# The network's second product in its first of four steps: sums of weighed rows in place of a product on TensorE, with new orders and banks

## The chip, the cores and the metric

The kernel runs on the 8 cores of one Trainium2 chip. Each core computes 256 of the 2,048 output rows; nothing is exchanged between cores. The metric is the device time of the slowest core in microseconds (us).

## The reference, cut to what matters

Two branches of one normalised input are multiplied and added to the input. The left branch is sliding-window attention. The right branch is a small network that thinks about the last token of the sequence in four steps and then gates every row.

```
xn = layernorm(x)                                   # x: 2 x 1024 x 256
# attention: 16 heads, 4 key heads, head size 128, window of 64 back
q, k, v = xn @ Wq.T, xn @ Wk.T, xn @ Wv.T
q, k = rope(rms_norm(q)), rope(rms_norm(k))
s = softmax(mask(q @ k.T / sqrt(128))) @ v @ Wo.T
# network: one row of 256 per batch
thought = layer_norm(xn)[:, -1] @ agg_w + agg_b
for _ in range(4):
    t = gelu(layer_norm(thought) @ d1_w + d1_b)     # d1_w: 256 x 1024, the first product
    thought = thought + (t @ d2_w + d2_b)           # d2_w: 1024 x 256, the second product
broadcast = thought @ bc_w + bc_b
g = silu(layer_norm(xn + sigmoid(xn @ gate_w + gate_b) * broadcast))
out = x + s * g
```

## The kernel before, in words

Everything is fp32. A core holds its 256 rows as tiles 1 and 2 of 128 rows, and tile 0 with the 64 rows before them, whose keys and values its window needs. The attention runs in 8 steps, one for each tile and key head with its four query heads: steps 0 to 3 belong to tile 1, steps 4 to 7 to tile 2.

The program is a set of named units, such as `Q:5` or `exp:5`. Each engine carries its units out in the order of a hand-kept table (`PE_ORDER`, `ACT_ORDER`, `DVE_ORDER`, `POOL_ORDER`, `SP_ORDER`) and waits on semaphores for the units of other engines that it needs. An engine never passes over a unit that has to wait. The table `BANKS` says which PSUM bank a product lands in, and behind which earlier product; a product waits until the earlier one has been read. `K_SLOTS` to `CT_SLOTS` do the same for SBUF buffers.

A step of the attention goes like this. `Q` (L404) projects the queries. ScalarE sums their squares (`qsq`, L678). VectorE turns them by position (`qrot` L929, `qcos` L938, `qadd` L945). GpSimd finds the factor and applies it (`rq` L769, `qmul` L802). TensorE transposes the result (`T`, L488), and ScalarE copies it out (`qTe`, L690). `S` (L504) makes the scores, `msk` (L952) and `mx` (L957) mask them and find their maxima, `exp` (L698) exponentiates, `rinv` and `norm` (L1092, L813) normalise. `X` (L512) transposes the probabilities, `C` (L529) multiplies them with the values, `O` (L540) projects the context; the eight `O` add up in one bank for each tile. `K`, `V` and `G` are the projections of keys, values and gate; `kT` transposes keys. `K:0` (L414, L416) is that of the 64 old rows.

The network's four steps, k = 0 to 3, are spread through the same queues. A step is `mean:k+1`, `cen`, `var`, `fve`, `root`, `ft` (the layer norm), `d1:k` (L580, the first product, 16 matmuls), `zz:k` (L1104, L1105) and `gelu:k`. Then the second product, in one of two forms:

- For the steps in `SUMMED`, here 1, 2 and 3, it is a weighted sum of the eight blocks of `d2_w`'s rows, weighed by the columns of gelu's result. ScalarE weighs block 0 into PSUM (`seed`, L730), VectorE adds blocks 1 to 4 in four instructions, each waiting for the one before (`gs`, L1010), GpSimd weighs blocks 5 to 7 and adds two of them (`gp`, L820, L822). `sum:k` on TensorE (L609, 24 matmuls of 64 columns) adds up over partitions. `th:k` (L1020, L1021) transposes and adds.
- For step 0 it is a product on TensorE: `d2:0` (L597, 16 matmuls of 256 columns), `trow:0` on ScalarE (L715), `d2T:0` on TensorE (L587), and `th:0` as a reduction and an addition on VectorE (L1025, L1027).

After step 3 come `bcv`, `bc` (L617) and the gate's chain, `gu` to `gg`, and at the very end `so` (L1153), `fin` (L856 on GpSimd or L1053 on VectorE) and the store of each tile.

Of the kernel before, what the change touches and what calls it, by code (L numbers as in the profile page):

```python
# [63 lines left out]

DVE_ORDER = units("""
    stats:1 xn:1 stats:2 xn:2 wplus:0 xTe:2 cen:0 tab:0 stats:0 krot:1 fve:0 kcos:1 krot:2 ft:0 kadd:1 kcos:2
    aggv:0 xn:0 kadd:2 agg:0 tab:1 cen:1 qrot:0 qrot:4 fve:1 qcos:0 qcos:4 ft:1 qadd:4 tab:2 qrot:5 zz:0 qadd:0
    qcos:5 qrot:1 qadd:5 krot:0 qcos:1 kcos:0 qadd:1 qrot:3 kadd:0 qcos:3 msk:4 th:0 mx:4 qadd:3 cen:2 qrot:7
    msk:5 fve:2 mx:5 qcos:7 ft:2 gbias:1 rinv:4 qadd:7 qrot:2 qcos:2 zz:1 qadd:2 gbias:2 gs:1 qmul:3 msk:7 th:1
    rinv:5 mx:7 cen:3 qrot:6 fve:3 qcos:6 rinv:7 ft:3 cTe:4 msk:0 msk:1 zz:2 mx:1 mx:0 qadd:6 gs:2 msk:3 rinv:1  # L70
    mx:3 th:2 cTe:5 cen:4 msk:2 rinv:3 mx:2 fve:4 rinv:0 msk:6 ft:4 mx:6 pTe:3 rinv:2 zz:3 pTe:0 gs:3 cTe:1 th:3
    bcv:0 rinv:6 hb:0 gu:2 gy:2 gu:1 gst:2 gy:1 gst:1 gz:2 gz:1 gg:1 so:1 gg:2 so:2 fin:2
""")
# [34 lines left out]


K_SLOTS = [[1], [2, 0]]  # L110
T_SLOTS = [[5, 7], [0], [4, 1, 2], [3, 6]]
PROB_SLOTS = [[2], [5, 1, 0], [4, 7, 3, 6]]
PT_SLOTS = [[4, 0, 6], [5, 1, 3], [7, 2]]
CT_SLOTS = [[7, 2], [4, 5, 1], [6], [3, 0]]
# [1103 lines left out]
```

## Time and profile before

| | |
|---|---|
| median of 2 runs | 89.5 us (89.48 to 89.52) |
| profiled execution, its own time | 89.66 us |
| its span on the slowest core (core 5) | 87.9 us |
| spans of the 8 cores | 85.3 to 87.9 us |
| busy on core 5: TensorE, VectorE, ScalarE, GpSimd | 82.3, 66.6, 53.6, 48.2 us |

The span runs from the first to the last instruction of a core; the profiled execution's time is 1.8 us longer than the longest span. PE is TensorE's matmuls, PEld its weight loads, DVE is VectorE, ACT is ScalarE, POOL is GpSimd, SP the engine that issues transfers. "Idle before" in a row is the time in which the engine stood still before it, and behind the arrow is who ended it. The granted clock is the share of TensorE's 2.4 GHz that it was given.

### The profile page before, as it was taken

To read this page: it belongs to the slowest core of one execution; us is meant where nothing else is said; L and a number is where in the kernel's file an instruction comes from. 1 tells how busy PE (TensorE), PEld (TensorE's weight loads), DVE (VectorE), ACT (ScalarE), POOL (GpSimd) and SP (SyncE) were. 2 spreads that over 40 slices of the span, in tenths; PEclk is the share of its full clock that TensorE was granted. 3 is DMA by queue.
4 is the path that set the end of the run, shared out by engine and by line. 5 is a ranking of instruction groups with operands and counts; after the bars stand their busy time and mean duration, and the time that the engine had idled before them with its cause. 6 is when DMAs were issued, how large, how long until landed. Compare 5 with 4: busy or idle time off the path is not lost.

```text
span 87.9 us, 1703 instructions; the slowest of 8 cores (85.3 to 87.9 us)
## 1 busy us (share of the span) xinstructions
PE 82.3 (94%) x506; PEld 57.0 (65%) x506; DVE 66.6 (76%) x164; ACT 53.6 (61%) x201; POOL 48.2 (55%) x78
## 2 busy tenths in 40 slices
PE   5969989999999899999999999999999999999950
PEld 5865534446533544767565878797996878888830
DVE  1125209995879999999999999999868898499350
ACT  2310173301778588998969987998999399430500
POOL 4001857597166942995498866696265770434030
PEclk9999999988888889999999999999999999999999
DMA  1499899998999999500020000000000000000011
GB/s 28 72 184 284 226 340 405 360 320 220 224 346 371 228 298 342 177 12 0 0 60 0 7 0 0 0 0 7 0 4 0 0 0 11 0 0 0 0 57 62
DMA packets 4059, 10.21 MB, mean 116 GB/s; under 512 B 593, under 2 KB 1682, under 8 KB 3794
## 3 DMA queue, kind: packets, MB, share of 16 engines
q1 hardware_dynamic: 4048, 10.11, 38.8%
q8 instruction: 4, 0.07, 0.3%
q14 instruction: 5, 0.04, 0.2%
q10 hardware_dynamic: 2, 0.00, 0.0%
HBM read 9.45 MB, written 0.26 MB: 110 GB/s over the span
## 4 chain that ended last, share of the span: by engine, by line
PE 52%; DVE 24%; DMA 11%; issue 5%; ACT 3%; SPq 2%; DVEq 0%
PE bank L540 16%; PE bank L404 11%; DMA colv<-cols 11%; PE bank L529 7%; PE bank L504 5%; PE bank L512 4%; DVE bank L938 4%; DVE t L945 3%; DVE t L929 3%; PE net L580 2%; DVE bank L952 2%; PE bank L488 2%; DVE net L1010 2%; DVE tab L893 2%; DVE th L1027 1%
## 5 line engine op out<-in xcount | busy, mean ns | idle before, releaser
L678 ACT ACTIVATE junk<-bank 128x128 bf16<-128x128 f32 (+1 forms) x44 | 11.6, 286 | 8.3 <-PE bank L425 5.1
L404 PE MATMUL bank<-Wq,xT 128*128 128x512 f32 x32 | 16.3, 639 | 0.0
L540 PE MATMUL bank<-Wo,cT 128*128 128x256 f32 x64 | 14.8, 379 | 0.0
L540 PEld LDWEIGHTS bank<-Wo,cT 128*128 128x128 f32 x64 | 11.9, 190 | 1.5
L813 POOL TENSOR_TENSOR prob<-prob,rinv 128x512 f32<-128x512 f32 x8 | 8.3, 1040 | 7.1 <-DVE rinv L1092 7.0
L698 ACT ACTIVATE prob<-bank,nb 128x128 f32<-128x128 f32 x32 | 11.4, 379 | 1.3 <-DVE nb L957 1.2
L404 PEld LDWEIGHTS bank<-Wq,xT 128*128 128x128 f32 x32 | 6.0, 202 | 5.8 <-issue 5.8
L678 ACT ACTIVATION_READ_ACCUMULATOR junk<-bank 128x1 f32 (+1 forms) x44 | 9.5, 216 | 0.0
L802 POOL TENSOR_TENSOR t<-t,rq 128x512 f32<-128x512 f32 x7 | 7.3, 1042 | 3.9 <-DVE t L945 3.8
L504 PE MATMUL bank<-kTb,qT 128*128 128x128 f32 x64 | 8.7, 279 | 0.1
L769 POOL TENSOR_TENSOR rq<-sse,neghalf 128x4 f32<-128x4 f32 x8 | 8.3, 1041 | 0.6
L504 PEld LDWEIGHTS bank<-kTb,qT 128*128 128x128 f32 x64 | 7.9, 192 | 0.3 <-ACT qT L690 0.3
L938 DVE TENSOR_TENSOR bank<-bank,tab 128x512 f32<-128x512 f32 (+1 forms) x11 | 7.4, 688 | 0.0
L698 ACT ACTIVATION_READ_ACCUMULATOR prob<-bank,nb 128x1 f32 x32 | 6.9, 217 | 0.0
L690 ACT ACTIVATE cT<-bank 128x512 f32<-128x512 f32 x5 | 3.0, 596 | 5.0 <-PE bank L529 4.3
L952 DVE TENSOR_TENSOR bank<-bank,maskt 128x512 f32<-128x512 f32 x8 | 5.4, 691 | 0.7 <-PE bank L504 0.7
L690 ACT ACTIVATE xT<-bank 128x256 f32<-128x256 f32 (+1 forms) x2 | 0.7, 331 | 8.4 <-PE bank L468 8.4
L459 PE MATMUL net<-ones 128*128 128x128 f32 x18 | 4.6, 430 | 1.0 <-POOL ones L771 1.0
L945 DVE TENSOR_TENSOR t<-bank,t 128x512 f32<-128x512 f32 x8 | 5.4, 676 | 0.0
L957 DVE TENSOR_REDUCE nb<-bank 128x4 f32<-128x512 f32 x8 | 5.4, 680 | 0.0
L929 DVE TENSOR_TENSOR t<-bank,tab 128x512 f32<-128x512 f32 x8 | 5.3, 678 | 0.0
L871 DVE BATCH_NORM_STATS2 lst<-xt 128x6 f32<-128x256 f32 (+1 forms) x3 | 1.3, 422 | 5.3 <-DMA xt<-x 5.3
(134 smaller groups left out, 185.1 us busy)
## 6 DMA issues: line engine op xcount, KB each, us to landing
...
```

The source lines that it names most:

```text
L404: last = nc.tensor.matmul(dst, xT[:, n, c, :], w[:, c, :], start=(c == 0), stop=(c == DC - 1))
L504: last = nc.tensor.matmul(bank[:, 128 * c:128 * c + 128].rearrange("p (a c) -> p a c", a=2), qT[:, s, 128 * c:128 * c + 128], windows[u], ...
L540: last = nc.tensor.matmul(projected(n), cT[:, slot(CT_SLOTS, s), 128 * h:128 * h + 128], Wo[:, G * j + h, :], start=(s == first_of(n) and ...
L678: last = nc.scalar.activation(junk[rows_, at % 2, 128 * h:128 * h + 128], bank_of(of, i)[rows_, 128 * h:128 * h + 128], ACT.Square, accum_ ...
L698: last = nc.scalar.activation(prob[:, b, 128 * c:128 * c + 128], bank_of("S", s)[:, 128 * c:128 * c + 128], ACT.Exp, bias=nb[:, s, c:c + 1 ...
L769: return nc.gpsimd.tensor_tensor(dst, tmp, neghalf[0:p, 0:w], ALU.pow)
L802: nc.gpsimd.tensor_tensor(turned, turned, rq[:, s, :].unsqueeze(2).to_broadcast([128, G, DH]), ALU.mult).then_inc(po["qmul"], 1)
L813: nc.gpsimd.tensor_tensor(p3, p3, rinv[:, s, :].unsqueeze(2).to_broadcast([128, 4, 128]), ALU.mult).then_inc(po["norm"], 1)
L929: nc.vector.tensor_tensor(swapped[rows_].rearrange("p (h a d) -> p h a d", h=4, a=2), halves, sin.rearrange("p m (a d) -> p m a d", a=2) . ...
L938: nc.vector.tensor_tensor(four, four, tabs[0][which][rows_, n:n + 1, :].to_broadcast([rows_.stop, 4, DH]), ALU.mult).then_inc(dv[kind], 1)
L945: nc.vector.tensor_tensor(total[rows_], bank_of(of, i)[rows_, :], swapped[rows_], ALU.add).then_inc(dv[kind], 1)
L952: nc.vector.tensor_tensor(four, four, maskt[:, tile_of(s) - 1].unsqueeze(2).to_broadcast([128, 2, 2, 128]), ALU.add).then_inc(dv["msk"], 1)
```

## The change

`SUMMED` becomes (0, 1, 2, 3): step 0 takes the form of the other three. The units `d2:0`, `trow:0` and `d2T:0` go; `seed:0` on ScalarE, `gs:0` on VectorE, `gp:0` on GpSimd and `sum:0` on TensorE come. No other line of code changes, but all five orders, the banks and the buffer slots are written anew. With them some units change their engine: `qmul:3` goes from VectorE to GpSimd, `norm:6` and `qTe:7` go to VectorE, `cTe:4` and `cTe:5` go to ScalarE and `cTe:6` to VectorE, both `fin` are on VectorE. Tile 2 now ends before tile 1: TensorE's last units are `O:7 C:3 O:2 O:3` where they were `O:0 O:2 C:6 O:1 O:6`. The DMA queue of the inputs is unchanged.

```diff
-SUMMED = (1, 2, 3)
+SUMMED = (0, 1, 2, 3)
 PE_ORDER = units("""
-    aggm:0 xT:0 kT:1 mean:1 Q:1 var:1 K:0 d1:0 kT:2 T:4 d2:0 Q:3 Q:7 T:5 S:4 d2T:0 Q:2 mean:2 S:5 G:1 var:2 T:1
-    V:2 G:2 d1:1 kT:0 T:7 Q:6 X:4 S:7 T:0 sum:1 C:4 mean:3 T:3 S:0 var:3 T:2 S:1 X:5 d1:2 X:7 C:5 S:3 C:7 O:4
+    aggm:0 xT:0 Q:1 mean:1 K:0 kT:1 var:1 kT:2 V:1 d1:0 T:4 Q:6 T:5 S:4 G:1 sum:0 S:5 mean:2 Q:7 var:2 T:0 Q:2
+    Q:3 d1:1 kT:0 T:6 G:2 X:4 S:0 X:5 C:4 T:1 sum:1 S:6 mean:3 O:4 var:3 T:2 C:5 S:1 d1:2 T:7 S:2 X:0 S:7 T:3
...
 DVE_ORDER = units("""
+    qadd:5 qcos:1 qcos:0 zz:0 qadd:0 qadd:1 gs:0 krot:0 msk:4 th:0 mx:4 kcos:0 cen:2 qrot:6 msk:5 fve:2 kadd:0
...
 POOL_ORDER = units("""
+    lrs:2 lrs:1 kr:2 root:0 lrs:0 rq:4 kr:1 kmul:1 rq:5 kmul:2 qmul:4 root:1 rq:0 qmul:5 rq:1 gp:0 rq:6 qmul:0
```

TensorE's queue from the first product of step 0, before (`d1:0 kT:2 T:4 d2:0 Q:3 Q:7 T:5 S:4 d2T:0 Q:2 mean:2`):

```order
L580 MATMUL net<-d_s,ft 32x256 x8
L477 MATMUL bank<-identf,kt 128x128 x4
L488 MATMUL bank<-identf,t 128x128 x4
L597 MATMUL net<-d_s,hT 32x256 x8
L404 MATMUL bank<-Wq,xT 128x512 x4
L488 MATMUL bank<-identf,t 128x128 x4
L504 MATMUL bank<-kTb,qT 128x128 x4
L587 MATMUL net<-identf,rows_out 128x128 x2
L404 MATMUL bank<-Wq,xT 128x512 x2
L557 MATMUL net<-th,mean_w 128x2
```

And in the change, from the same first product (`V:1` ahead of it, then `d1:0 T:4 Q:6 T:5 S:4 G:1 sum:0 S:5 mean:2`):

```order
L404 MATMUL bank<-Wv,xT 128x512 x2
L580 MATMUL net<-d_s,ft 32x256 x8
L488 MATMUL bank<-identf,t 128x128 x4
L404 MATMUL bank<-Wq,xT 128x512 x2
L488 MATMUL bank<-identf,t 128x128 x4
L504 MATMUL bank<-kTb,qT 128x128 x4
L404 MATMUL bank<-Wg,xT 128x256 x2
L609 MATMUL net<-gs,ones 32x64 x4
L609 MATMUL net<-gp,ones 32x64 x8
L504 MATMUL bank<-kTb,qT 128x128 x4
L557 MATMUL net<-th,mean_w 128x2
```

The second product L597 and the transpose L587 are gone, L609 stands one query projection, two transposes, one set of scores and a gate projection behind L580, and one more set of scores stands between L609 and the mean L557. (The listing counts a matmul of the program once; the profile shows two for it.)

VectorE's queue around the network's `zz:0` (L1104, L1105), before:

```order
L929 TENSOR_TENSOR t<-bank,tab 128x512
L1104 STREAM_TRANSPOSE zt<-net 128x256
L1105 TENSOR_TENSOR zz<-zt,colv 128x8
L945 TENSOR_TENSOR t<-bank,t 128x512
L938 TENSOR_TENSOR bank<-bank,tab 128x512
```

And in the change, from `ft:1` (L992) to `th:0` (L1021):

```order
L992 SCALAR_TENSOR_TENSOR ft<-f_sc,frs,colv 128x2
L945 TENSOR_TENSOR t<-bank,t 128x512
L938 TENSOR_TENSOR bank<-bank,tab 128x512 x2
L1104 STREAM_TRANSPOSE zt<-net 128x256
L1105 TENSOR_TENSOR zz<-zt,colv 128x8
L945 TENSOR_TENSOR t<-bank,t 128x512 x2
L1010 SCALAR_TENSOR_TENSOR net<-d_s,gv,net 128x256 x3
L1010 SCALAR_TENSOR_TENSOR gs<-d_s,gv,net 128x256
L929 TENSOR_TENSOR kt<-bank,tab 64x512
L952 TENSOR_TENSOR bank<-bank,maskt 128x512
L1020 STREAM_TRANSPOSE zs<-net 128x64
L1021 TENSOR_TENSOR th<-zs,thb 128x2
```

Two additions of queries (L945) now stand between `zz:0` and the four weighings L1010, and one rotation and one mask between these and `th:0`.

## Rows read from the trace of the kernel before

**Rows 1.** The page: the busy time of each engine on core 5.

```profile
PE 82.3 (94%) x506; PEld 57.0 (65%) x506; DVE 66.6 (76%) x164; ACT 53.6 (61%) x201; POOL 48.2 (55%) x78
```

**Rows 2.** TensorE in order of time: start, length, idle before; its gaps after 6 us.

```profile
12.81 0.35 PE L557 MATMUL net<-colv,mean_w 128*128 128x2 f32 x2 [0.38 <-DMA colv<-cols]
...
29.81 1.26 PE L597 MATMUL net<-d_s,hT 128*32 128x256 f32 x16 [0.25 <-ACT hT L724]
...
81.17 3.62 PE L540 MATMUL bank<-Wo,cT 128*128 128x256 f32 x16
```

**Rows 3.** The same view: the products that go, the sum's form, each with its successor.

```profile
31.00 3.96 PE L404 MATMUL bank<-Wq,xT 128*128 128x512 f32 x8
...
36.13 0.38 PE L587 MATMUL net<-identf,rows_out 128*128 128x128 f32 x2
36.35 1.88 PE L404 MATMUL bank<-Wq,xT 128*128 128x512 f32 x4
...
49.40 0.32 PE L609 MATMUL net<-gs,ones 128*32 128x64 f32 x8
...
49.87 0.70 PE L529 MATMUL bank<-pT,Vb 128*128 128x256 f32 x2
```

**Rows 4.** VectorE, step 1: the four weighings and what follows them.

```profile
46.92 1.52 DVE L1010 SCALAR_TENSOR_TENSOR net<-d_s,gv,net 128x256 f32<-128x256 f32 x3
48.48 0.48 DVE L1010 SCALAR_TENSOR_TENSOR gs<-d_s,gv,net 128x256 f32<-128x256 f32 x1
48.87 0.69 DVE L1044 TENSOR_TENSOR t<-t,rq 128x512 f32<-128x512 f32 x1
```

**Rows 5.** GpSimd and ScalarE, all steps: busy, mean ns; their parts of a sum.

```profile
L820 POOL TENSOR_TENSOR gp<-d_s,gv 128x768 f32<-128x768 f32 x3 | 4.4, 1467 | 1.4 <-ACT gv L720 1.4
L822 POOL TENSOR_TENSOR gp<-gp 128x256 f32<-128x256 f32 x3 | 2.2, 726 | 0.2
L730 ACT ACTIVATE net<-d_s,gv 128x256 f32<-128x256 f32 x3 | 1.4, 475 | 0.1
```

**Rows 6.** Core 5: PE, PEld, DVE, ACT, POOL busy, granted clock, DMA share, GB/s.

```profile
22.00:30.00 8.00, 7.75 (x47) 3.77 (x49) 7.05 (x18) 5.55 (x29) 4.43 (x8) 0.81 0.99 300
30.00:37.00 7.00, 7.00 (x40) 3.91 (x33) 6.81 (x13) 6.34 (x31) 4.17 (x6) 0.93 0.84 277
37.00:50.00 13.00, 12.95 (x100) 8.29 (x99) 12.76 (x30) 11.70 (x43) 10.17 (x13) 1.00 0.06 15
```

**Rows 7.** TensorE in order of time, from `Q:1` to `kT:2`.

```profile
22.40 2.37 PE L404 MATMUL bank<-Wq,xT 128*128 128x512 f32 x4
24.59 0.31 PE L561 MATMUL net<-sq,mean_w 128*128 128x2 f32 x2
...
27.10 1.26 PE L580 MATMUL net<-d_s,ft 128*32 128x256 f32 x16
28.29 0.75 PE L477 MATMUL bank<-identf,kt 128*128 128x128 f32 x4
```

**Rows 8.** VectorE in order of time: `fve:1`, `tab:2`, and short additions of step 0.

```profile
24.94 0.22 DVE L980 TENSOR_SCALAR fve<-net 128x1 f32<-128x1 f32 x1 [0.56 <-PE net L561]
...
27.01 1.34 DVE L893 TENSOR_TENSOR tab<-rope_s,qk_w 64x128 f32<-64x128 f32 x2
...
29.35 0.17 DVE L1105 TENSOR_TENSOR zz<-zt,colv 128x8 f32<-128x8 f32 x1
...
37.12 1.03 DVE L1027 TENSOR_TENSOR th<-dsum,thb 128x2 f32<-128x2 f32 x1
```

**Rows 9.** TensorE on other cores: core 0 at `d2:0`, core 3 at `mean:2`.

```profile
27.59 1.07 PE L597 MATMUL net<-d_s,hT 128*32 128x256 f32 x16 [0.89 <-ACT hT L724]
...
37.10 0.38 PE L557 MATMUL net<-th,mean_w 128*128 128x2 f32 x2 [0.68 <-DVE th L1027]
```

**Rows 10.** GpSimd on core 5, in order of time, while `th:0` stood.

```profile
37.02 1.00 POOL L769 TENSOR_TENSOR kr<-kve,neghalf 64x4 f32<-64x4 f32 x1
```

**Rows 11.** Core 0 in a stretch, columns as in rows 6.

```profile
24.00:26.00 2.00, 2.00 (x24) 0.84 (x20) 2.00 (x5) 1.98 (x7) 1.05 (x2) 1.00 0.98 318
```

More of the change, by code:

```diff
@@ L50 @@
 PE_ORDER = units("""
-    warm:0 warm:1 warm:2 warm:3 xT:1 warm:4 rep:0 warm:5 Ka:1 xT:2 K:1 Ka:2 K:2 mean:0 Q:0 var:0 Q:4 V:1 Q:5
-    aggm:0 xT:0 kT:1 mean:1 Q:1 var:1 K:0 d1:0 kT:2 T:4 d2:0 Q:3 Q:7 T:5 S:4 d2T:0 Q:2 mean:2 S:5 G:1 var:2 T:1
-    V:2 G:2 d1:1 kT:0 T:7 Q:6 X:4 S:7 T:0 sum:1 C:4 mean:3 T:3 S:0 var:3 T:2 S:1 X:5 d1:2 X:7 C:5 S:3 C:7 O:4
-    sum:2 T:6 S:2 mean:4 X:1 O:5 var:4 S:6 X:3 C:1 d1:3 X:0 C:3 O:7 C:0 sum:3 X:2 O:3 bc:0 C:2 X:6 O:0 O:2 C:6
-    O:1 O:6
+    warm:0 warm:1 warm:2 warm:3 xT:1 warm:4 rep:0 warm:5 Ka:1 xT:2 K:1 Ka:2 K:2 mean:0 Q:4 var:0 Q:0 V:2 Q:5
@@ L56 @@
+    aggm:0 xT:0 Q:1 mean:1 K:0 kT:1 var:1 kT:2 V:1 d1:0 T:4 Q:6 T:5 S:4 G:1 sum:0 S:5 mean:2 Q:7 var:2 T:0 Q:2
+    Q:3 d1:1 kT:0 T:6 G:2 X:4 S:0 X:5 C:4 T:1 sum:1 S:6 mean:3 O:4 var:3 T:2 C:5 S:1 d1:2 T:7 S:2 X:0 S:7 T:3
+    O:5 sum:2 X:6 C:0 mean:4 C:6 S:3 var:4 X:1 O:6 d1:3 X:7 C:1 O:0 C:7 sum:3 X:2 O:1 bc:0 X:3 C:2 O:7 C:3 O:2
+    O:3
 """)
 ACT_ORDER = units("""
-    xTe:1 ksq:1 ksq:2 qsq:0 xTe:0 ve:1 qsq:4 qsq:1 qsq:5 gelu:0 kTe:1 ve:0 ksq:0 trow:0 kTe:2 qsq:3 qTe:4 qsq:7
-    qTe:5 rows:0 exp:4 qsq:2 exp:5 ve:2 gelu:1 seed:1 qTe:7 qTe:1 kTe:0 pTe:4 qsq:6 qTe:0 exp:7 qTe:3 qTe:2
@@ L61 @@
-    pTe:5 gelu:2 pTe:7 seed:2 exp:1 cTe:7 exp:3 qTe:6 exp:0 pTe:1 exp:2 gelu:3 seed:3 cTe:3 gate:1 gate:2 exp:6
-    pTe:2 cTe:0 cTe:2 pTe:6 cTe:6 silu:1 silu:2
+    xTe:1 ksq:2 ksq:1 qsq:4 qsq:0 ve:2 qsq:5 xTe:0 qsq:1 ksq:0 kTe:1 kTe:2 ve:1 gelu:0 seed:0 qTe:4 ve:0 qsq:6
+    qTe:5 exp:4 rows:0 qTe:0 qsq:7 exp:5 qsq:2 gelu:1 kTe:0 seed:1 qTe:6 pTe:4 qsq:3 cTe:4 pTe:5 qTe:1 exp:0
+    qTe:2 exp:6 cTe:5 gelu:2 seed:2 exp:1 pTe:0 gate:1 pTe:6 qTe:3 exp:7 exp:2 cTe:0 gelu:3 seed:3 exp:3 gate:2
+    cTe:7 pTe:2 cTe:2 pTe:3 cTe:3 silu:2 silu:1
@@ L63 @@
 """)
 DVE_ORDER = units("""
[L66 to L70, printed above, removed]
@@ L71 @@
-    mx:3 th:2 cTe:5 cen:4 msk:2 rinv:3 mx:2 fve:4 rinv:0 msk:6 ft:4 mx:6 pTe:3 rinv:2 zz:3 pTe:0 gs:3 cTe:1 th:3
-    bcv:0 rinv:6 hb:0 gu:2 gy:2 gu:1 gst:2 gy:1 gst:1 gz:2 gz:1 gg:1 so:1 gg:2 so:2 fin:2
+    stats:1 xn:1 stats:2 xn:2 wplus:0 xTe:2 cen:0 tab:0 tab:1 krot:1 fve:0 stats:0 krot:2 qrot:4 ft:0 xn:0
+    aggv:0 kcos:1 qcos:4 agg:0 kadd:1 kcos:2 qrot:5 qadd:4 kadd:2 cen:1 qrot:1 qrot:0 fve:1 tab:2 qcos:5 ft:1
+    qadd:5 qcos:1 qcos:0 zz:0 qadd:0 qadd:1 gs:0 krot:0 msk:4 th:0 mx:4 kcos:0 cen:2 qrot:6 msk:5 fve:2 kadd:0
@@ L73 @@
+    mx:5 qcos:6 ft:2 qadd:6 qrot:7 rinv:4 gbias:1 qcos:7 rinv:5 zz:1 qadd:7 qrot:2 gbias:2 gs:1 msk:0 qcos:2
+    th:1 qadd:2 mx:0 cen:3 msk:6 fve:3 mx:6 qrot:3 ft:3 rinv:0 qcos:3 msk:1 qadd:3 zz:2 qTe:7 mx:1 rinv:6 gs:2
+    norm:6 msk:7 th:2 msk:2 rinv:1 mx:7 cen:4 cTe:6 mx:2 fve:4 msk:3 ft:4 rinv:7 pTe:1 rinv:2 mx:3 zz:3 pTe:7
+    gs:3 cTe:1 rinv:3 th:3 bcv:0 hb:0 gu:2 gu:1 gy:2 gst:2 gy:1 gst:1 gz:2 gz:1 gg:2 so:2 gg:1 fin:2 so:1 fin:1
 """)
 POOL_ORDER = units("""
-    lrs:2 lrs:1 kr:1 kr:2 root:0 lrs:0 kmul:1 rq:0 kmul:2 rq:4 root:1 qmul:4 rq:5 rq:1 qmul:5 rq:3 qmul:1 kr:0
@@ L77 @@
-    qmul:0 rq:7 root:2 kmul:0 qmul:7 norm:4 gp:1 rq:2 qmul:2 norm:5 root:3 norm:7 rq:6 gp:2 qmul:6 norm:1 norm:3
-    root:4 norm:0 norm:2 gp:3 norm:6 grs:2 grs:1 fin:1
+    lrs:2 lrs:1 kr:2 root:0 lrs:0 rq:4 kr:1 kmul:1 rq:5 kmul:2 qmul:4 root:1 rq:0 qmul:5 rq:1 gp:0 rq:6 qmul:0
+    kr:0 root:2 kmul:0 qmul:1 qmul:6 norm:4 norm:5 gp:1 rq:2 rq:7 qmul:2 qmul:7 root:3 rq:3 norm:0 qmul:3 gp:2
+    norm:1 root:4 norm:7 norm:2 gp:3 norm:3 grs:2 grs:1
 """)
 SP_ORDER = units("""
-    vcopy:1 vcopy:2 store:1 store:2
+    vcopy:2 vcopy:1 store:2 store:1
@@ L86 @@
     """
-        K:2 Q:1 S:4 V:2 Q:6 O:4
+        Q:0 T:0 kT:0 S:0 S:1 C:6 X:2
     """,
     """
-        K:1 xT:0 K:0 Q:2 S:1 T:6 S:6
+        Q:1 S:4 Q:2 C:5 X:0 C:0 C:1 C:3
     """,
     """
-        xT:2 Q:5 Q:7 kT:0 C:4 C:5 X:3 C:0
+        K:1 K:0 Q:3 T:3 S:3 X:3
     """,
     """
-        V:1 kT:2 T:5 G:1 S:0 C:2
+        V:2 xT:0 V:1 T:4 G:1 G:2 X:5 O:4
     """,
     """
-        rep:0 Q:4 T:4 T:1 S:7 X:5 X:7 S:2 C:3 X:2 X:6 C:6
+        rep:0 K:2 kT:1 S:5 X:4 T:1 X:6 X:1 C:7 C:2
     """,
     """
-        xT:1 kT:1 Q:3 G:2 X:4 T:3 S:3 C:1 O:3
+        xT:2 Q:4 kT:2 Q:6 T:6 S:6 T:7 S:7 O:0
     """,
     """
-        Q:0 S:5 T:7 T:0 T:2 C:7 X:1 X:0
+        xT:1 Q:5 T:5 Q:7 C:4 T:2 S:2 X:7
     """,
 )]
[L110 to L114, printed above, removed]
+K_SLOTS = [[2, 0], [1]]
+T_SLOTS = [[5, 6], [0, 7], [4, 2, 3], [1]]
+PROB_SLOTS = [[1], [4, 0, 2], [5, 6, 7, 3]]
+PT_SLOTS = [[5, 0, 3], [1, 2], [4, 6, 7]]
+CT_SLOTS = [[0, 2], [4, 7], [5, 6, 1, 3]]
 def slot(table, i):
```

## The prediction

> **What bounds the kernel now.** I read the page first: TensorE is busy for 82.3 of 87.9 us, VectorE for 66.6, ScalarE and GpSimd for some 50 [rows 1]. A busy share alone doesn't say who sets the end, so I read TensorE in order of time. From 12.81 us, where it has waited for the `colv` transfer, to the end of its last group at 84.8 us it stands still once for more than 0.1 us: 0.25 us ahead of `d2:0`, for ScalarE's gelu [rows 2]. The reader is to see that TensorE's work between these two points, 72 us of it, is the time. An edit is worth what it takes out of TensorE's queue and the gaps that it closes, less the waits that it brings. What follows the last matmul (a product, an addition and the store of one tile) has the same form in both kernels, and costs the same.
>
> **What goes from TensorE.** `d2:0` stands from 29.81 us to 31.00, its successor's start [rows 2, 3]: 1.19 us. `d2T:0` stands from 36.13 to 36.35 [rows 3]: 0.22 us. The 0.25 us gap is there because `d2:0` follows gelu closely, and goes with it.
>
> **What comes to TensorE.** `sum:0`, in the form of `sum:1`, which stands from 49.40 to 49.87 [rows 3]: 0.47 us. The other units are the same in another order, and moving them doesn't change their sum. Net: 1.19 + 0.22 + 0.25 - 0.47 = 1.19 us less.
>
> **What comes to the others.** VectorE gets `gs:0`, like step 1's from 46.92 to 48.87: 1.95 us [rows 4]. GpSimd gets `gp:0`, 1.47 + 0.73 = 2.2 us, and ScalarE `seed:0`, 0.48 us, nearly what `trow:0` took [rows 5]. The units that change their engine are copies of 0.6 to 0.7 us and multiplications of 0.7 us (VectorE) or 1.0 us (GpSimd), and nearly cancel on each. The value copies, which SP now issues in the other order, need `ve:2` first, and that copy moves forward to a time when ScalarE is mostly idle; I cost them at nothing. All this is free as long as the result is there when TensorE asks. The cover: between 22 and 50 us GpSimd is idle for 3.6 + 2.8 + 2.8 us, so `gp:0` fits. VectorE is idle for only 0.95 + 0.19 + 0.24 = 1.4 us [rows 6], less than it gets. That is the tight cover; it is relieved by `qmul:3` (0.69 us, the last of [rows 4]), `cTe:4` and `cTe:5`, which leave VectorE in this stretch.
>
> **Is it there in time?** I walked the queues of core 5 from `Q:1` on with the trace's lengths, 0.6 us for a VectorE instruction of 512 columns.
> - `d1:0`: two units now stand ahead of it that stood behind, `kT:2`, under 0.6 us, and `V:1`, which has the shape of `Q:1`, 2.19 us at this clock. So it moves from 27.10 to some 29.8 us [rows 7]. `var:1` now comes after `K:0`, which fills 24.83 to 27.10, so at 26.9 us; `fve:1` comes 0.35 us after it [rows 7, 8]; then VectorE has `tab:2`, 1.3 us [rows 8], `qcos:5`, 0.6 us, and `ft:1`. It is through at 29.4 to 29.6 us. A tie with 0.3 us to spare, and none where TensorE's clock is higher: the wait is 0 to 0.5 us.
> - `sum:0` stands behind `T:4 Q:6 T:5 S:4 G:1`, 4.9 us of TensorE's work after `d1:0`. The chain beside it: what VectorE still has ahead of `zz:0` (0.5 us), `zz:0` (0.55), gelu and seed with their latencies (0.8), what is left of `qadd:1` (0.5), `gs:0` (1.95) and a latency of 0.1, 4.4 us in all. 0.5 us to spare. `gp:0` ends earlier still.
> - `mean:2` stands behind `sum:0` and `S:5`, 0.9 us more. VectorE has `krot:0` and `msk:4` ahead of `th:0`, 1.2 us that run from the end of `gs:0`, so the half microsecond of `sum:0` serves here again. The wait is 0 to 0.4 us.
> - From `d1:1` on the same turn has the 4 to 5 us that it has now in steps 1 to 3, and TensorE doesn't wait there now.
>
> The nearest rows where TensorE waited for this loop are 0.89 us at `d2:0` and 0.68 us at `mean:2`, on cores that started earlier and ended earlier than core 5 [rows 9]. They mark how dear a missed turn gets; the walk finds the new places looser. I take 0.1 us of new waits in all, nearer to the walk than to these rows, and keep 0 and 1.2 us as ends.
>
> **The sum** against the profiled execution: 89.66 - 1.19 + 0.1 = 88.57 us. The median of the runs shown is 0.16 us below that execution, so the forecast is 88.4 us.
>
> **What speaks against it.** `th:0` took 1.03 us where the like addition `zz:0` took 0.17 [rows 8], and it lasted about as long as a GpSimd instruction beside it, 37.02 to 38.02 us [rows 10]. Both additions read two operands from SBUF and lie on the chain to `sum:0` and `mean:2`. Each can be held by 1.03 - 0.17 = 0.86 us when GpSimd is at work, and GpSimd is given 2.2 us more. With some 0.4 us of it covered, up to 0.45 us of each reaches TensorE. The Trainium skill, "SBUF — State Buffer", Who interferes with whom, states as a rule that a VectorE instruction with two SBUF inputs contends with a GpSimd instruction that reads SBUF. By that rule the trace's one long addition is no accident, and the sum would go towards the second case below; without it, it stays at the forecast.
>
> **The rivals.**
> - *Forecast, 0.62.* TensorE stays almost gapless: 88.4 us, with waits of 0 to 0.5 us 88.3 to 88.8.
> - *The waits take the gain, 0.18.* `zz:0` and `th:0` are held by GpSimd and the tie at `d1:0` is lost: 0.45 + 0.45 + 0.3 = 1.2 us of idle time of TensorE at `sum:0`, `mean:2` and `d1:0`, so 89.5 us. For it: [rows 8 to 10]. Against it: the slack in the walk.
> - *The clock comes back early, 0.08.* Core 5 is granted 0.81 of 2.4 GHz from 22 to 30 us and 0.93 on the mean to 37 us [rows 6]; core 0 has 1.00 at 24 us [rows 11]. If core 5 had it from 24 us on, 6 x 0.19 + 7 x 0.07 = 1.6 us less: 86.8 us. Nothing in the change asks for it.
> - *The clock stays down, 0.06.* Four projections of 512 columns (`Q:6 Q:7 Q:2 Q:3`) now stand between 31 and 43 us. If 0.81 lasted to their end, 13 x 0.19 less the 0.5 us already paid, 2.0 us more: 90.4 us. Against it: core 0's clock is at 1.00 while TensorE is busy for all of the stretch [rows 11]. The Trainium skill, "TensorE: Matmul & The Clock Gate", states as a rule that a die goes to 13/16 of its clock once three of its cores run dense matmuls, and keeps it while that load lasts. By that rule the longer case would be the likely one; the trace agrees with the level and disagrees with the keeping.
> - *VectorE becomes the bound, slower, 0.06.* The place is between `d1:0` and `O:4`. VectorE gets 1.95 us; if what relieves it leaves too late to count and two held additions (1.7 us) and the tie (0.5 us) come on top, it is 4.2 us behind with about 0.9 us of slack at its `T` and `S` units. TensorE waits for 3.3 us and saves 1.2: 91.6 us. It decides as soon as `qadd` and `msk` come later than their `T` and `exp` need. Against it: TensorE waits for none of them after 31 us [rows 6], though VectorE is as full there.
>
> That the change doesn't do what it says can't be: the two products are gone from TensorE's queue.
>
> **How the numbers follow.** The predicted time is the forecast's, 88.4 us. The range holds it and the case of the waits, and leaves out both clock cases and the slow one: 87.7 to 89.7 us. Two per cent of 89.5 us is 1.8 us, about what a measurement of this kernel can tell from no change. Faster by more, under 87.7 us: the early clock and a tail of the forecast, 0.10. Slower by more, over 91.3 us: the last rival, 0.05. Within: 0.85.
>
> **What would show it.** Right: no rows of L597 and L587, TensorE's busy time down by about 0.9 us, no idle time over 0.3 us ahead of L580, L609 and L557, and some 1.1 us less from the start of `mean:0` to the end of the last L540 group. Wrong: idle time of TensorE at 29 us for "DVE ft", before L609 for "DVE gs" or "POOL gp", before L557 for "DVE th", or at L488 and L504, where VectorE would be late; or a clock under 1.00 past 34 us on core 5. The start counts too: core 5 is the slowest because its `colv` comes late, at 12.7 us, and another arrival would move the end one for one, without the change's doing.

## The result and the profile after

The changed kernel is a little slower. The ratio of its time to the kernel before is 1.0053, with an interval of 1.0027 to 1.008. The medians are 89.69 us in 43 runs and 89.32 us in 42 runs; they are of all runs, while a ratio, here and below, leaves out the slow ones, in which one die lagged at a lower clock or the time was over 1.5% above the fastest. By the ratio the kernel takes 0.5% more time where the prediction had 1.2% less; the time is just inside the range of 87.7 to 89.7 us, but on the other side of no change.

The profiled execution took 90.57 us. Its slowest core, core 5, was granted less clock than in the profile of before (0.949 on the mean), so I read core 7, which has the same mean clock as in the profile before, 0.967. On core 7 the stretch from the start of `mean:0` to the end of the last matmul took 71.65 us before and takes 72.73 us now. On core 4 it went from 72.27 to 72.53 us; the other cores lie between 71.1 and 72.2 us before and between 72.0 and 72.9 now. The start of a core varies by more than that, so all comparisons of stretches below count from `mean:0`.

The page of the changed kernel, core 5:

```profile
PE 81.3 (91%) x512; PEld 56.3 (63%) x512; DVE 70.7 (80%) x169; ACT 54.3 (61%) x201; POOL 48.8 (55%) x79
```

TensorE's busy time fell by 1.0 us against [rows 1], where the sum had 0.9. But 0.7 us of that lies ahead of `mean:0`, where nothing was changed, and only 0.3 us behind it (71.6 us listed as busy before, 71.3 now), so this row doesn't confirm the sum. VectorE's busy time rose by 4.1 us. `gs:0` is 1.95 us of that, a `fin` that moved to it 0.4 us; the other units that came to it and left it balance. What is left has to come from instructions that were there before, and became longer.

TensorE in order of time on core 7 (start, length, idle before and who ended it), from the first product of step 0 to the second wait:

```profile
28.34 1.26 PE L580 MATMUL net<-d_s,ft 128*32 128x256 f32 x16
29.53 0.75 PE L488 MATMUL bank<-identf,t 128*128 128x128 f32 x4
...
34.58 0.32 PE L609 MATMUL net<-gs,ones 128*32 128x64 f32 x8
34.72 0.41 PE L609 MATMUL net<-gp,ones 128*32 128x64 f32 x16
...
46.17 1.13 PE L504 MATMUL bank<-kTb,qT 128*128 128x128 f32 x8 [0.62 <-ACT kTb L690]
...
55.35 1.07 PE L580 MATMUL net<-d_s,ft 128*32 128x256 f32 x16 [0.21 <-DVE ft L992]
...
59.05 1.13 PE L504 MATMUL bank<-kTb,qT 128*128 128x128 f32 x8 [0.71 <-DVE qT L917]
```

`d1:0`, `sum:0` and `mean:2` come without a wait here. After them stand three waits that weren't there before: 0.62 us before `S:0`, for the copy `kTe:0`; 0.21 us before `d1:2`; 0.71 us before `S:7`, for the copy `qTe:7`. They are 1.54 us in all, and on every core the same within about 0.1 us. Cores 0 to 3, whose clock is higher, also wait 0.45 to 0.60 us before `mean:2`. On core 5 the clock itself went as in the kernel before. Its windows, with the columns of [rows 6]:

```profile
22.00:30.00 8.00, 8.00 (x32) 3.52 (x35) 7.96 (x18) 3.62 (x21) 5.98 (x9) 0.81 1.03 256
30.00:37.00 7.00, 7.00 (x70) 4.72 (x71) 6.47 (x14) 6.68 (x16) 6.17 (x8) 0.94 0.94 273
37.00:50.00 13.00, 12.32 (x73) 7.82 (x73) 12.82 (x29) 10.57 (x48) 9.84 (x13) 1.00 0.17 36
```

The granted clock is 0.81, 0.94 and 1.00 where it was 0.81, 0.93 and 1.00. On core 0 it came back some 2 us later than before (0.81 from 22 to 24 us, where it was 0.95). TensorE misses 0.68 us of the third stretch; 0.63 us of it is the wait at `S:0` on this core.

Why are the copies late? VectorE on core 7, the network's short additions:

```profile
40.66 1.01 DVE L992 SCALAR_TENSOR_TENSOR ft<-f_sc,frs,colv 128x2 f32<-128x2 f32 x1
...
44.37 1.03 DVE L1105 TENSOR_TENSOR zz<-zt,colv 128x8 f32<-128x8 f32 x1
...
52.24 1.00 DVE L976 TENSOR_TENSOR thb<-th,colv 128x2 f32<-128x2 f32 x1
...
57.55 0.75 DVE L1105 TENSOR_TENSOR zz<-zt,colv 128x8 f32<-128x8 f32 x1
58.23 0.68 DVE L917 COPY qT<-bank 128x512 f32<-128x512 f32 x1
```

And GpSimd on the same core around them:

```profile
40.62 1.03 POOL L802 TENSOR_TENSOR t<-t,rq 128x512 f32<-128x512 f32 x1
42.35 1.04 POOL L802 TENSOR_TENSOR t<-t,rq 128x512 f32<-128x512 f32 x1 [0.70 <-DVE t L945]
43.35 2.04 POOL L813 TENSOR_TENSOR prob<-prob,rinv 128x512 f32<-128x512 f32 x2
...
51.19 2.04 POOL L802 TENSOR_TENSOR t<-t,rq 128x512 f32<-128x512 f32 x2 [0.68 <-DVE t L945]
...
57.24 1.04 POOL L802 TENSOR_TENSOR t<-t,rq 128x512 f32<-128x512 f32 x1 [0.38 <-DVE t L945]
```

An addition of 2 or 8 numbers in each partition stands for up to 1.03 us, where it needs 0.15 to 0.21 us. Each ends 0.01 to 0.02 us after a GpSimd multiplication does: 41.67 after 41.65, 45.40 after 45.39, 53.24 after 53.23, 58.30 after 58.28. I call such an addition held. Not every GpSimd instruction holds one. These stand beside its powers of 4 numbers in each partition (L769), on the same core, and take their shortest length:

```profile
27.42 1.01 POOL L769 TENSOR_TENSOR rq<-sse,neghalf 128x4 f32<-128x4 f32 x1
29.67 1.01 POOL L769 TENSOR_TENSOR rq<-sse,neghalf 128x4 f32<-128x4 f32 x1
...
27.47 0.20 DVE L992 SCALAR_TENSOR_TENSOR ft<-f_sc,frs,colv 128x2 f32<-128x2 f32 x1
30.15 0.17 DVE L1105 TENSOR_TENSOR zz<-zt,colv 128x8 f32<-128x8 f32 x1
```

Counting what `sq`, `f_sc`, `thb`, `ft`, `zz`, `th` and the two `sums` of a core take beyond their shortest length gives 3.2 us on core 5 before (nine held instructions) and 6.1 us on core 7 after (ten, each for up to 0.86 us; 6.4 us on core 5). The table product `tab:2` goes the other way, from 1.34 us [rows 8] to 0.48 us: before, it ended at 28.35 us, behind a GpSimd multiplication that ran from 27.17 to 28.21 us, and seems to have been held as well. So VectorE's busy time is roughly accounted for: 1.95 + 0.4 + 2.9 for the held additions - 0.86 = 4.4 us, where the page has 4.1; the listed lengths of neighbours overlap a little.

### The profile page after: what moved, and what is told of

It is laid out like the page before. It is cut to its first block, busy times and chain, and to the rows that moved or that the text cites. A ratio compares the mean times of both kernels' runs of the same rounds, so it can differ in the third digit from the quotient of the medians.

```text
span 88.9 us, 1724 instructions; the slowest of 8 cores (85.2 to 88.9 us)
## 1 busy us (share of the span) xinstructions
PE 81.3 (91%) x512; PEld 56.3 (63%) x512; DVE 70.7 (80%) x169; ACT 54.3 (61%) x201; POOL 48.8 (55%) x79
## 4 chain that ended last, share of the span: by engine, by line
PE 61%; DVE 24%; DMA 7%; issue 5%; SPq 0%; DVEq 0%
PE bank L404 17%; PE bank L540 14%; DMA Wk<-wk 7%; PE bank L529 6%; PE bank L425 6%; DVE bank L938 4%; PE bank L504 3%; PE bank L512 3%; DVE t L929 3%; DVE bank L952 3%; DVE t L945 3%; PE bank L414 3%; PE net L580 2%; DVE nb L957 2%; PE bank L488 2%
## 5 line engine op out<-in xcount | busy, mean ns | idle before, releaser
L813 POOL TENSOR_TENSOR prob<-prob,rinv 128x512 f32<-128x512 f32 x7 | 7.2, 1039 | 4.9 <-DVE rinv L1092 4.9
L802 POOL TENSOR_TENSOR t<-t,rq 128x512 f32<-128x512 f32 x8 | 8.3, 1039 | 1.8 <-DVE t L945 1.8
L769 POOL TENSOR_TENSOR rq<-sse,neghalf 128x4 f32<-128x4 f32 x8 | 8.1, 1012 | 0.6
L425 PE MATMUL bank<-Wk,xT 128*128 128x512 f32 x8 | 5.4, 804 | 1.7 <-DMA Wk<-wk 1.7
L820 POOL TENSOR_TENSOR gp<-d_s,gv 128x768 f32<-128x768 f32 x4 | 5.9, 1466 | 1.5 <-ACT gv L720 1.4
L690 ACT ACTIVATE cT<-bank 128x512 f32<-128x512 f32 x6 | 3.6, 604 | 4.8 <-PE bank L529 4.8
L840 POOL TENSOR_TENSOR frs<-fve,neghalf 128x1 f32<-128x1 f32 x5 | 2.8, 553 | 6.4 <-DVE fve L980 6.4
L1010 DVE SCALAR_TENSOR_TENSOR net<-d_s,gv,net 128x256 f32<-128x256 f32 x12 | 5.8, 484 | 0.5 <-ACT net L730 0.2
```

The lines of the kernel that those rows point to most:

```text
L425: product = nc.tensor.matmul(bank_of("K", n)[:, :], xT[:, n, c, :], Wk[:, c, :], start=(c == 0), stop=(c == DC - 1))
L769: return nc.gpsimd.tensor_tensor(dst, tmp, neghalf[0:p, 0:w], ALU.pow)
L802: nc.gpsimd.tensor_tensor(turned, turned, rq[:, s, :].unsqueeze(2).to_broadcast([128, G, DH]), ALU.mult).then_inc(po["qmul"], 1)
L813: nc.gpsimd.tensor_tensor(p3, p3, rinv[:, s, :].unsqueeze(2).to_broadcast([128, 4, 128]), ALU.mult).then_inc(po["norm"], 1)
```

## The experiments

Two theories were set against each other. **Held additions**: GpSimd's instructions hold VectorE's instructions that read two operands from SBUF; the new orders put more and longer meetings of the two ahead of the copies that TensorE needs. **Plain load**: VectorE, full between 22 and 50 us, got 1.95 us more, and that alone makes it late. These runs fell on chips where TensorE is granted its full clock nearly all the time, so the kernel before takes 87.7 to 88.5 us there; all ratios are to the kernel before on the same chip.

**The changed kernel again**, as a measure.

> The changed kernel once more, beside the three others, as their measure: 1.005 of the kernel before, and TensorE waits of about 0.6 us before S:0 (for kTe:0), 0.2 us before d1:2 (for ft:3) and 0.7 us before S:7 (for qTe:7) on every core, whatever the theory.

Measured: 1.0029, interval 0.9987 to 1.0072. The waits of 0.62, 0.21 and 0.71 us are there on all cores. At full clock two more appear: 0.60 us before `mean:2` and 0.75 to 0.86 us before `d1:0`. VectorE on core 3, ahead of that first product:

```profile
21.92 0.97 DVE L971 SCALAR_TENSOR_TENSOR sq<-cent 128x2 f32<-128x2 f32 x1
22.82 0.15 DVE L974 TENSOR_TENSOR f_sc<-cent,colv 128x2 f32<-128x2 f32 x1
22.89 1.00 DVE L976 TENSOR_TENSOR thb<-th,colv 128x2 f32<-128x2 f32 x1
```

Two held instructions, 1.66 us between them, stand ahead of `ft:1`. From `mean:0` to the last matmul it is 71.7 to 72.2 us.

**Additions fed from PSUM.** The edit, the same for both kernels:

```diff
-                    link(nc.vector.transpose(zt[:, :], net_row))
-                    nc.vector.tensor_tensor(zz[:, i], zt[:, :].rearrange("p (b r) -> p b r", r=STRIP)[:, :, 0], d1_b,
+                    link(nc.vector.transpose(net_turned, net_row))
+                    nc.vector.tensor_tensor(zz[:, i], net_turned.rearrange("p (b r) -> p b r", r=STRIP)[:, :, 0], d1_b,
...
-                    link(nc.vector.transpose(zs[:, :], NET[:, 256:256 + DC * STRIP]))
+                    link(nc.vector.transpose(NET[:, 384:384 + DC * STRIP], NET[:, 256:256 + DC * STRIP]))
...
-                nc.vector.tensor_tensor(f_sc[:, m, :], cent[:, m, :], gamma, ALU.mult).then_inc(dve_sc, 1)
+                nc.vector.tensor_tensor(net_fsc, cent[:, m, :], gamma, ALU.mult).then_inc(dve_sc, 1)
```

(`ft` reads `net_fsc` too. `var` on TensorE waits for `f_sc` instead of `sq`, since both now touch the same bank. `th:0` of the kernel before has another form, L1027, and keeps its two operands in SBUF.)

> The changed kernel with the network's short additions fed from PSUM: the transposes of zz and th and the product f_sc are written to PSUM, so that zz (L1105), th (L1021) and ft (L992) have one operand in SBUF instead of two. Theory of the held additions (GpSimd holds VectorE's instructions with two SBUF operands): none of the three lasts over 0.35 us, VectorE gets back 0.8 us at ft:2, 0.85 us at zz:1 and 0.6 us at zz:2; the waits before S:0 and S:7 fall from 0.6 and 0.7 us to under 0.3 us each; the ratio to the kernel before falls from 1.005 to 0.991 to 0.996. Theory of the plain load (VectorE's 1.95 us of gs:0 in a full stretch is what makes it late): the additions may be shorter, but the waits keep most of their length, ratio 1.002 to 1.005.

Measured: 0.9726, interval 0.9677 to 0.9774, which is 2.4 us less than the kernel before and beyond what the theory of the held additions had. None of `zz`, `th` and `ft` is held any more. The waits before `mean:2`, `S:0`, `d1:2` and `S:7` are gone on all cores; that before `d1:0` stays at 0.75 us, behind `sq` and `thb`, which still read two operands from SBUF.

> The kernel before with the same additions fed from PSUM. Theory of the held additions: here they were held too (th:0 1.03 us, th:1 0.69 us) but where TensorE had slack, so the time stays, 0.997 to 1.001, with the wait before d2:0 as it was. Theory of the plain load: the same, 0.998 to 1.002. A ratio clearly under 0.997 would mean that the PSUM form is faster for another reason, and would take its gain in the changed kernel from the held additions.

Measured: 0.9879, interval 0.9836 to 0.9923. Both theories missed this: the kernel before gains 1.1 us. The wait of 0.90 us before `d2:0` is there on all cores, and 0.68 us before `mean:2` on four of them, behind `th:0`, which is held as ever. The stretch of the kernel from `d1:1` to `d1:2` fell from 11.15 us to 10.44 us on every core, though the profile of before shows no idle time of TensorE there. The time is in the distances between the starts. TensorE on core 5 of the kernel before, from `X:4`:

```profile
47.25 0.60 PE L512 MATMUL bank<-identf,prob 128*128 128x128 f32 x4
47.90 1.13 PE L504 MATMUL bank<-kTb,qT 128*128 128x128 f32 x8
...
50.40 0.59 PE L529 MATMUL bank<-pT,Va 128*128 128x256 f32 x2
51.09 0.38 PE L557 MATMUL net<-th,mean_w 128*128 128x2 f32 x2
```

The same four in the kernel before, fed from PSUM (its lines are numbered one higher):

```profile
44.07 0.60 PE L513 MATMUL bank<-identf,prob 128*128 128x128 f32 x4
44.51 1.06 PE L505 MATMUL bank<-kTb,qT 128*128 128x128 f32 x8
...
46.94 0.59 PE L530 MATMUL bank<-pT,Va 128*128 128x256 f32 x2
47.37 0.28 PE L558 MATMUL net<-th,mean_w 128*128 128x2 f32 x2
```

From start to start it is 0.65 us against 0.44, and 0.69 us against 0.43: short waits of about 0.2 us each, which the listed length of a group covers, since a group's modelled end lies 0.16 us past the next one's possible start. So the kernel before waited for its own held additions too.

**Two copies moved by one place.**

```diff
-    qTe:5 exp:4 rows:0 qTe:0 qsq:7 exp:5 qsq:2 gelu:1 kTe:0 seed:1 qTe:6 pTe:4 qsq:3 cTe:4 pTe:5 qTe:1 exp:0
+    qTe:5 exp:4 rows:0 qTe:0 qsq:7 exp:5 qsq:2 kTe:0 gelu:1 seed:1 qTe:6 pTe:4 qsq:3 cTe:4 pTe:5 qTe:1 exp:0
...
-    th:1 qadd:2 mx:0 cen:3 msk:6 fve:3 mx:6 qrot:3 ft:3 rinv:0 qcos:3 msk:1 qadd:3 zz:2 qTe:7 mx:1 rinv:6 gs:2
+    th:1 qadd:2 mx:0 cen:3 msk:6 fve:3 mx:6 qrot:3 ft:3 rinv:0 qcos:3 msk:1 qadd:3 qTe:7 zz:2 mx:1 rinv:6 gs:2
```

> The changed kernel with two units moved by one place: kTe:0 ahead of gelu:1 on ScalarE, qTe:7 ahead of zz:2 on VectorE. Theory of the held additions: both copies are late only because zz:1 and zz:2 stand in front of them and are held, so the waits before S:0 and S:7 vanish, about 1.2 us, and what sum:1 and sum:2 have to spare covers the rest; ratio 0.990 to 0.996. Theory of the plain load: VectorE is late by its load, and the wait shows again at another unit a little later; ratio 1.000 to 1.005.

Measured: 0.9969, interval 0.9928 to 1.001, which is 0.6% below the changed kernel's 1.0029, with intervals that overlap, and between the two expectations. The waits before `S:0` and `S:7` are gone, as the first theory said, but 0.70 us before `X:5` came in place of the first, as the second would have it: for `gbias:2` (L1126), which stands behind the same held `zz:1` on VectorE. From `mean:0` to the last matmul it is 71.1 us against 71.7: one wait of 0.7 us won, the other only passed on. Moving what waits doesn't cure a queue that is late.

**Freed to the end.** On top of the PSUM form:

```diff
-                link(nc.vector.scalar_tensor_tensor(out=cent[:, m, :], in0=src, scalar=NET[:, 0:1],
+                nc.vector.scalar_tensor_tensor(out=cent[:, m, :], in0=src, scalar=NET[:, 0:1],
+                                               in1=NET[:, 1:2].to_broadcast([128, DC]), op0=ALU.subtract, op1=ALU.subtract)
+                link(nc.vector.scalar_tensor_tensor(out=net_cent, in0=src, scalar=NET[:, 0:1],
...
-                                               in1=cent[:, m, :], op0=ALU.mult, op1=ALU.mult).then_inc(dve_sq, 1)
+                                               in1=net_cent, op0=ALU.mult, op1=ALU.mult).then_inc(dve_sq, 1)
-                nc.vector.tensor_tensor(net_fsc, cent[:, m, :], gamma, ALU.mult).then_inc(dve_sc, 1)
-                if m >= 1:
-                    nc.vector.tensor_tensor(thb[:, m - 1, :], th[:, m - 1, :], d2_b, ALU.add)
+                nc.vector.tensor_tensor(net_fsc, net_cent, gamma, ALU.mult).then_inc(dve_sc, 1)
...
+                for c in range(DC):
+                    last = nc.vector.scalar_tensor_tensor(out=th[:, 1 + k, c:c + 1], in0=of[c], scalar=d2_b[:, c:c + 1],
+                                                          in1=th[:, k, c:c + 1], op0=ALU.add, op1=ALU.add)
```

> The PSUM form of the changed kernel taken to the end: the centred row is also kept in PSUM, so that sq (L971) and f_sc (L974) read one operand from SBUF, thb (L976) is gone and th adds its bias in two short instructions instead. In the PSUM form TensorE still waited 0.75 us before d1:0, behind sq and thb of cen:1, which stood 0.97 and 1.00 us. Theory of the held additions: these two are the cause of that wait, it falls to under 0.2 us, and the kernel is 0.4 to 0.8 us faster than the PSUM form (0.9726): 0.964 to 0.969 of the kernel before. Theory of the plain load: the wait before d1:0 is due to tab:2 and qcos:5 ahead of ft:1 and stays over 0.5 us, ratio 0.971 to 0.975.

Measured: 0.961, interval 0.956 to 0.966, a median of 84.11 us against 87.72. The theory of the plain load falls here for these orders: `tab:2` and `qcos:5` are still ahead of `ft:1`, and the wait is gone. TensorE on core 1, the slowest, from `d1:0` to `mean:2`, and at `S:7`, where the changed kernel waited:

```profile
25.87 1.07 PE L581 MATMUL net<-d_s,ft 128*32 128x256 f32 x16
26.87 0.66 PE L489 MATMUL bank<-identf,t 128*128 128x128 f32 x4
...
31.84 1.16 PE L505 MATMUL bank<-kTb,qT 128*128 128x128 f32 x8
32.84 0.37 PE L558 MATMUL net<-th,mean_w 128*128 128x2 f32 x2
...
53.62 1.06 PE L505 MATMUL bank<-kTb,qT 128*128 128x128 f32 x8
```

No core shows idle time of TensorE over 0.1 us after `mean:0`. From there to the last matmul it is 67.7 us on all eight cores, 4.0 us less than in the changed kernel at the same clock; of these, 2.9 us stood there as idle time; the other 1.1 us must lie between starts, since the products are the same. The held time is down from 6.5 us to 0.2 us (in one `sums`). The page:

```profile
PE 76.7 (94%) x512; PEld 54.9 (67%) x512; DVE 65.9 (81%) x174; ACT 54.3 (66%) x201; POOL 48.6 (59%) x79
```

VectorE is busy for 4.7 us less than in the changed kernel (70.6 us in its repeated run) with five instructions more.

> The kernel before with the same edits, so without held additions as well. Its waits before d2:0 (0.9 us at full clock) are for gelu and should stay, that before mean:2 (0.7 us, for th:0) should go. Theory of the held additions: 0.978 to 0.988 of the kernel before, and the changed kernel without them is 1.0 to 1.8 us faster than this one, which is the gain that the prediction expected of the change. Theory of the plain load: the changed kernel without held additions is at most 0.5 us faster than this one.

Measured: 0.9844, interval 0.9798 to 0.989. The wait of 0.90 us before `d2:0` stays, that before `mean:2` is gone. So without held additions the change is worth 0.961 against 0.984, about 2.1 us; more than either theory had, and more than the prediction's 1.19 us. The stretch from `mean:0` to the last matmul says the same, 69.4 to 69.9 us on six cores against 67.7; cores 0 and 2, at 70.4 and 71.1 us, lost 0.8 and 1.2 us more ahead of projections of queries and values, one of these gaps to a transfer. The working of the prediction explains most of it once the gap has its size at full clock: 0.94 us of TensorE's work and 0.90 us of gap (on core 5 of the profile of before, at 0.81, the gap was 0.25 us [rows 2]).

**Less work on VectorE.** The kernel leaves out three of the four weighings of step 0.

```diff
-                for b in range(1, 5):
+                for b in (range(1, 5) if k else (4,)):
```

> The changed kernel with three of the four weighings of step 0 left out (blocks 1 to 3 of the second product's weights are not added in step 0), which takes 1.5 us of work off VectorE between zz:0 and krot:0 and leaves the GpSimd instructions in place. Theory of the held additions: the load gave only a part; VectorE is 1.5 us earlier, but zz:1, ft:2 and zz:2 still meet GpSimd's instructions and are held, and at least half of the 1.5 us of waits at S:0, d1:2 and S:7 stays; ratio 0.995 to 1.003. Theory of the plain load: the waits before mean:2, S:0, d1:2 and S:7 vanish, ratio 0.985 to 0.992.

Measured: 0.9958, interval 0.9924 to 0.9992, inside what the first theory had. The wait before `mean:2` is gone, that before `S:0` fell from 0.62 to 0.40 us; those before `d1:0` (0.75), `d1:2` (0.21) and `S:7` (0.71 us) stay to the hundredth. VectorE's 1.5 us were worth some 1.1 us of TensorE's stretch, which is 70.7 us. So the load isn't innocent: with held additions in the queue, what it adds is passed on in this stretch. But all of it is carried without a wait when they are gone (0.961, above).

**The old form in the new orders.**

```diff
-SUMMED = (0, 1, 2, 3)
+SUMMED = (1, 2, 3)
...
-    ... T:5 S:4 G:1 sum:0 S:5 ...
+    ... T:5 S:4 d2:0 G:1 d2T:0 S:5 ...
```

> The orders, banks and slots of the changed kernel, but step 0's second product on TensorE again (d2:0 behind S:4, d2T:0 where sum:0 stood, trow:0 behind qTe:5, without seed:0, gs:0 and gp:0). TensorE has 0.94 us more to do than in the changed kernel and VectorE 1.8 us less. Theory of the held additions: the orders carry the waits, since they decide which addition meets which GpSimd instruction; the waits at S:0 and S:7 stay in large part and the kernel is slower than both, 1.008 to 1.018. Theory of the plain load: without gs:0 the waits are gone, and it is as fast as the kernel before, 0.997 to 1.003.

Measured: 1.0045, interval 1.0012 to 1.0077; both missed, the first by too much and the second by too little, though the interval reaches into the second's range. Without `gs:0`, `gp:0` and `seed:0` the wait before `mean:2` is gone, but there are still 0.75 us before `d1:0`, 0.45 before `S:0`, 0.21 before `d1:2` and 0.71 before `S:7`, and 5.8 us of held time. So most of the waits come with the new orders, and not with the new form: 2.1 us of the 2.9. The half microsecond before `mean:2` and a part of `S:0` are the new form's.

**One GpSimd instruction cut short.** The kernel leaves out the normalising of all but 16 columns of step 5's probabilities.

```diff
+                if s == 5:
+                    nc.gpsimd.tensor_tensor(p3[:, :, 0:4], p3[:, :, 0:4], rinv[:, s, :].unsqueeze(2).to_broadcast([128, 4, 4]),
+                                            ALU.mult).then_inc(po["norm"], 1)
+                    return
```

> The changed kernel with GpSimd's norm:5 (L813) cut from 512 columns to 16, so that step 5's probabilities stay unnormalised but for 16 columns; nothing on VectorE is changed. In the changed kernel zz:1 stood 1.03 us and ended with that instruction. Theory of the held additions: zz:1 takes 0.17 to 0.45 us, the wait before S:0 (0.62 us) goes, and VectorE, 0.6 to 0.85 us earlier from there, takes some of the wait before S:7 as well; ratio 0.988 to 0.998. Theory of the plain load: VectorE's work is the same, GpSimd was not late, so zz:1 and the waits stay, ratio 1.002 to 1.006.

Measured: 0.9984, interval 0.993 to 1.0038, between the two expectations and too wide to tell from the changed kernel's. The trace is the sharper witness. GpSimd and VectorE on core 0 (lines up to four higher):

```profile
41.85 1.04 POOL L817 TENSOR_TENSOR prob<-prob,rinv 128x512 f32<-128x512 f32 x1
42.85 0.22 POOL L814 TENSOR_TENSOR prob<-prob,rinv 128x16 f32<-128x16 f32 x1
...
42.88 0.20 DVE L1109 TENSOR_TENSOR zz<-zt,colv 128x8 f32<-128x8 f32 x1
```

`zz:1` takes 0.20 us where it took 1.03, with nothing changed on VectorE; the wait before `S:0` is gone; the stretch from `mean:0` to the last matmul is 70.9 us where it was 71.7. The wait before `S:7` stays at 0.71 us, against the expectation: `thb` (1.00 us) and `zz:2` (0.75 us) further on are held as before.

**The new form in the old orders.** From the kernel before: `sum:0` for `d2T:0`, `d2:0` and `trow:0` out, `seed:0` behind `gelu:0`, `gs:0` behind `qadd:0`, `gp:0` behind `qmul:5`.

> The kernel before with step 0 in the new form and nothing else moved: d2:0 and d2T:0 leave TensorE, sum:0 stands where d2T:0 stood, seed:0 behind gelu:0, gs:0 behind qadd:0, gp:0 behind qmul:5. Theory of the held additions: what decides is which additions meet a GpSimd instruction; the held time lies between that of the kernel before (3.2 us) and that of the changed one (6.5 us), and the time between 0.988 and 1.006 with it. Theory of the plain load: with the rotations of the next steps queued behind gs:0, TensorE waits 1 us or more for T:5 and the scores in this stretch, ratio 1.003 to 1.015.

Measured: 1.0316, interval 1.0244 to 1.0388, slower than either theory had. TensorE on core 2:

```profile
28.45 1.95 PE L404 MATMUL bank<-Wq,xT 128*128 128x512 f32 x4 [2.00 <-ACT kTb L690]
31.82 1.96 PE L404 MATMUL bank<-Wq,xT 128*128 128x512 f32 x4 [1.42 <-DVE t L945]
```

The product `d2:0` used to stand in the time that TensorE had to wait for gelu anyway. Without it `Q:3` stands there; its bank is free only after `kTe:1`, which ScalarE has behind `gelu:0` and now `seed:0`. The 2.00 us are there on seven cores; on core 0 it is 2.20 us, and a transfer ended it. `Q:7` follows 3.37 us after `Q:3`, where the product needs 1.95 us; on the four other cores that list the two products apart the distance is the same within 0.01 us, though two list a gap of only 0.41 and 0.53 us. It waits for `qadd:5`, which has to read `Q:5` out of the bank that `Q:7` takes. VectorE on core 2 has `gs:0` just ahead of that, and the two units between them wait behind it:

```profile
27.82 1.54 DVE L1010 SCALAR_TENSOR_TENSOR net<-d_s,gv,net 128x256 f32<-128x256 f32 x3 [0.18 <-ACT net L730]
29.40 0.48 DVE L1010 SCALAR_TENSOR_TENSOR gs<-d_s,gv,net 128x256 f32<-128x256 f32 x1
...
30.99 0.68 DVE L945 TENSOR_TENSOR t<-bank,t 128x512 f32<-128x512 f32 x1
```

Without these 1.98 us `qadd:5` would have been done before `Q:3` was through. So new orders were needed, and neither theory has the whole: the held time is only 3.6 to 4.0 us, the wait of 1.42 us is the plain load's, much as the second theory had it, and the 2.00 us before `Q:3` are mostly neither's (some 0.4 us of them are `seed:0`).

## Why the prediction was wrong

**What bounds the kernel**: right, but read too coarsely. TensorE does set the time. That it stood still only once was wrong: about 0.7 us of short waits lie between the starts of groups from `d1:1` to `d1:2` (11.15 us there against 10.44 with the additions freed), under the modelled ends.

**The terms of the sum**: the work terms held, 0.94 us in all (1.19 + 0.22 - 0.47). What shows it are the two kernels with the additions freed: behind `mean:0` TensorE is listed as busy for 68.5 to 68.9 us in the one and 67.7 us in the other. With the gap, the change gave 2.1 us there, at full clock. The gap was taken from a core at 0.81, 0.25 us; at full clock it is 0.90 us, which [rows 9] showed.

**Is it there in time?** The first turn came out as walked on the cores of the slow clock: `d1:0` without a wait (17.0 us after `mean:0` on core 5, 29.9 us on its axis, where the walk had 29.8), `sum:0` without a wait, `mean:2` with none on the four cores of core 5's die and up to 0.60 us on the others. Where the clock is higher the walk had no slack at `d1:0` and a wait of up to 0.5 us; at full clock it was 0.75 to 0.86 us, because `sq` and `thb` ahead of `ft:1` were held.

**The step that failed** is the last of that walk: "From `d1:1` on the same turn has the 4 to 5 us that it has now in steps 1 to 3, and TensorE doesn't wait there now." The turn of the network wasn't the point. The new orders put other units, `kTe:0`, `gbias:2` and `qTe:7`, close behind `zz:1` and `zz:2`, and put `ft:2`, `zz:1`, `thb` and `zz:2` against GpSimd's multiplications of 1.0 us. That stretch was taken over from the old order without walking the new one with held lengths, and it holds 1.54 us of waits where the sum had 0.1 in all. 89.66 - 1.19 + 1.54 = 90.0 us for the profiled execution, less 0.16 us as before: 89.9 us, close to what was measured. That it is so close is in part luck: the sum leaves out the waits between starts, some 0.7 us in the kernel before and 1.1 us in the changed one at full clock.

**What speaks against it** had the mechanism and its price: 0.86 us for a held addition was measured to the hundredth at `zz:1`. It was applied to `zz:0` and `th:0` alone, though, and given a chance of 0.18. But `zz`, `th`, `ft`, `sq` and `thb` can all be held, in every step, and each was in one place or another; `zz:0`, beside a power, was not (0.17 us above). The Trainium skill, "SBUF — State Buffer", Who interferes with whom, says that a VectorE instruction with two SBUF inputs contends with a GpSimd instruction that reads SBUF, and one with at most one SBUF input, outside certain modes, doesn't. The traces agree with the second half: 6.5 us of held time with two such inputs, 0.2 us with one. With the first they agree for GpSimd's multiplications of 512 columns and not for its powers, which read SBUF too and, `th:0` of the kernel before apart, held none. The trace of before already had nine held instructions on core 5, of which the prediction quoted one, and that the one that fits least: it stood beside a power. The other eight would have said that any short addition beside a multiplication is to be walked with up to 1.03 us.

**The rivals.** The waits take the gain, 89.5 us: nearest to the truth in size and cause, wrong in place. Both clock cases: neither came, as the windows of core 5 above show. VectorE as the bound: TensorE did wait for units behind VectorE's, for 1.54 us where that rival had 3.3. That VectorE was busy for 4.1 us more, near the rival's 4.2, is chance; those 4.2 us were lateness, added up from other terms.

**The version that beats both** is the changed kernel with the network's short additions freed: 0.961 of the kernel before, 84.11 us against 87.72.
